# Second routing stage without the shared expert's product, and token ranks from one scan and three products

## The chip, the cores and the metric

The kernel runs on one NeuronCore of a Trainium2 chip. The engines have names of their own in the profile: PE multiplies matrices (PEld is its weight load, which overlaps it), DVE is the vector engine, ACT the scalar engine, POOL the GpSimd engine, SP the engine that issues most of the transfers. The metric is the device time of one launch in microseconds (us); lower is better. Before the change it is 2295.71 us, the median of three runs (2295.21 to 2298.41).

## The reference

Two layers, each an attention over a context and a mixture of eight experts, work on 2048 tokens of width 256. The change touches the two mixtures and what ends the second one:

```python
# layer 0: one expert per token
route = jax.nn.softmax(logits, axis=1)              # logits = x @ router_w + router_b
for e in range(num_experts):
    y = jax.nn.silu(a) * g @ w2[e]                  # a, g = split(x @ w1[e])
    out = jnp.where((max_ind == e)[:, None], y, out)
out = out * max_prob
# layer 1: two experts per token, a shared expert, a normalization
topk_w, topk_idx = jax.lax.top_k(probs, TOP_K)      # probs = softmax(flat @ gate_W)
out = 0.5 * jax.nn.gelu(flat @ shared_W + shared_b, approximate=False)
for e in range(n_exp):
    h = jax.nn.gelu(flat @ W1[e] + b1[e], approximate=False)
    out = out + combine[:, e:e + 1] * (h @ W2[e] + b2[e])
out = (out - mean) * jax.lax.rsqrt(var + LN_EPS) * gamma + beta
```

All tensors are float32, and each of these multiplications stands in the trace as two records of TensorE.

## The kernel before, in words

Each layer is a chain of blocks: projection, attention, `route`, `experts`, and after the second layer `combine`. A block holds one instruction list per engine, in the order in which the code writes it; engines meet only through semaphores inside a block, and at the end of a block all five meet in a barrier. Nothing is reordered by a scheduler. "First" and "second" routing or expert stage below mean layer 0 and layer 1.

`route` works through four chunks of 512 tokens. The orders of PE and ACT are two hand-written tables, `PE_ROUTE` and `ACT_ROUTE`, of steps and chunk numbers:
- N (ACT, DVE): normalize the chunk. T: PE transposes it, ACT copies it out of the accumulator into a ring `xnT` of two buffers. S: PE multiplies it with the gate's weights.
- `choose` (DVE) takes the best experts of each token and builds `onehot`, a table of 0 and 1 by assignment and expert (32 columns in layer 0, 64 in layer 1). `gates` (DVE, after step E, an exponential on ACT) makes the weights of the experts.
- N on PE is `number`: the rank of each token within its expert. One product with a triangular matrix counts within a tile of 128 tokens, then one product with ones for each earlier tile of the chunk (three in layer 0, seven in layer 1), then one for each earlier chunk. `place` (DVE) waits for it and turns ranks into row numbers. DVE's order is choose, gates, place of a chunk, then the normalization of the chunk after the next.
- `scatter` (POOL) sends 4 (layer 0) or 8 (layer 1) groups of 128 rows per chunk to DRAM by these numbers, and in layer 1 a `copy` of the next chunk's rows stands between two scatters.
- Sh, in layer 1 alone: PE multiplies the chunk with the shared expert's weights (`share`, two products of 256 columns and one bias product for each of 4 tiles), ACT copies the result out. After the last chunk ACT does one Gelu and DVE one halving over all 4096 columns; SP then writes these 2 MB to `acc` in DRAM, to which the experts' results are added.
- After the last chunk four products sum up the experts' totals, and `name` (DVE) works out which expert owns each tile of 128 rows. SP waits for that and loads the first two tiles' expert weights (`load_up`, 2 MB a tile in layer 0, 1 MB in layer 1); the second-layer weights `w2` were issued earlier on the same queue.

`experts` goes through 23 tiles of 128 rows (layer 0) or 39 (layer 1). SP loads a tile's rows, PE transposes them (`turn`), DVE copies them out (`turn_out`), PE multiplies with the first weights (`rise`, 32 or 64 records), ACT and DVE apply the activation, PE multiplies with the second (`fall`, 16 records), DVE scales the result (`out`), and POOL adds it into `acc` with an indirect DMA, one at a time. SP loads the weights of tile t as soon as `rise(t-2)` has ended. `combine` reads `acc` back in four pieces of 512 KB, normalizes on DVE and writes the output.

Of the kernel before, what the change touches and what calls it, by code (L numbers as in the profile page):

```python
# [15 lines left out]
P = 128  # L16
# [1292 lines left out]
def load_up(sp, b, io, l, t):  # L1309
# [6 lines left out]
PE_ROUTE = (("T", 0), ("S", 0), ("T", 1), ("S", 1), ("N", 0), ("Sh", 0), ("T", 2), ("N", 1), ("S", 2), ("Sh", 1),  # L1316
            ("T", 3), ("N", 2), ("S", 3), ("Sh", 2), ("N", 3), ("Sh", 3))


ACT_ROUTE = (("N", 0), ("T", 0), ("N", 1), ("T", 1), ("E", 0), ("N", 2), ("T", 2), ("E", 1), ("Sh", 0), ("N", 3),  # L1320
             ("T", 3), ("E", 2), ("Sh", 1), ("E", 3), ("Sh", 2), ("Sh", 3))


def route(nc, b, io, l):
# [5 lines left out]
    b.used = 0  # L1330
    xall = b.carve([P, top * NT, ROW])
    xnT = [b.xnT, b.carve([P, DC, QC])]
    shared = b.carve([P, NT, D])
    gate_w = b.carve([P, DC, E])
    gate_b = b.carve([1, E])
    shared_w = b.carve([P, DC, D])
    shared_b = b.carve([1, D])
# [3 lines left out]
    onehot = b.carve([P, NCH, A, E])  # L1341
    part = b.carve([P, NCH, E])
    hits = b.carve([P, A, E])
# [18 lines left out]
    loaded, turned, copied, logit, chain, onehots, parted, ranked, numbered, twin, placed = (b.sem(n + x) for x in (  # L1362
        "loaded", "turned", "copied", "logit", "chain", "onehots", "parted", "ranked", "numbered", "twin", "placed"))
    shifted, exped, gated, shares, shared_out, active, halved, totals, named, initial, sent = (b.sem(n + x) for x in (
        "shifted", "exped", "gated", "shares", "shared_out", "active", "halved", "totals", "named", "initial",
        "sent"))
    SPARE = b.bank[7][:, E:E + E]
    rows = [xall[:, r * NT:(r + 1) * NT, :] for r in range(top)]
    LOADS = 16 * (5 if l == 0 else 6)
# [13 lines left out]
    with nc.Block() as block:  # L1383
        @block.sync
        def _(sp):
# [4 lines left out]
            if l == 0:  # L1390
                sp.dma_start(gate_b, io["gate_bias"].rearrange("(a n) -> a n", a=1)).then_inc(loaded, 16)
                sp.dma_start(b.acc[0][0:S, :].rearrange("(t p) d -> p t d", p=P), b.x[:, :, :]).then_inc(initial, 16)
            else:
                sp.dma_start(shared_w, io["shared_w"].rearrange("(c p) n -> p c n", p=P)).then_inc(loaded, 16)
                sp.dma_start(shared_b, io["shared_b"].rearrange("(a n) -> a n", a=1)).then_inc(loaded, 16)
# [11 lines left out]
        def _(act):  # L1407
            act.preload_act_table_set(LN_EXP)

            def copy_turned(c):  # L1410
                for kk in range(DC):
                    act.wait_ge(turned, DC * c + kk + 1)
                    if c >= 2:
                        act.wait_ge(logit, c - 1)
                        if l == 1:
                            act.wait_ge(shares, 2 * (c - 1))
                    act.activation(xnT[c % 2][:, kk, :], b.bank[kk][:, :], ACT.Copy).then_inc(copied, 1)

            def shared_copy(c):

                for half in range(2):
                    act.wait_ge(shares, 2 * c + half + 1)
                    act.activation(shared[:, c * TC + 2 * half:c * TC + 2 * half + 2, :],
                                   b.bank[4 + half].rearrange("p (j d) -> p j d", j=2), ACT.Copy
                                   ).then_inc(shared_out, 1)
# [6 lines left out]
            run = {"N": lambda c: norm_scalar(act, b, c, s), "T": copy_turned, "E": gate_exp, "Sh": shared_copy}  # L1432
            for step, c in ACT_ROUTE:
                if l == 1 or step != "Sh":
                    run[step](c)
            if l == 1:
# [536 lines left out]
```

## Time and profile before

| what | value |
|---|---|
| median of three runs | 2295.71 us (2295.21 to 2298.41) |
| the profiled execution's own time | 2295.66 us |
| its span | 2293.9 us |
| PE, DVE, ACT, POOL busy | 91%, 58%, 53%, 27% of the span |
| mean granted TensorE clock | 0.923 of full speed |
| first routing stage, to the first transposition of the first expert stage | 734.3 to 802.9 us |
| second routing stage, likewise | 1851.6 to 1968.9 us |
| last block (`combine`) | from 2266.7 us |

A row of the timeline gives the start and the time of one or several merged instructions, the engine, the line of the code and the operation, and in brackets the idle time of that engine just before it and what ended it. "SPq" is an instruction that issues a transfer; its time is that of issuing, not of the transfer.

### The profile page before, as it was taken

How to read it: one execution, taken by the hardware profiler on the slowest of the kernel's cores; microseconds unless marked ns; L12 is line 12 of the kernel's file. 1: busy time of each engine (PE TensorE's matmuls, PEld its weight loads, DVE VectorE, ACT ScalarE, POOL GpSimd, SP SyncE). 2: the span in 40 equal slices, each digit the busy share in tenths (PEclk: the TensorE clock that was granted, in tenths of full speed). 3: DMA queues.
4: the chain of work that ended last, by engine and by line, in shares of the span. 5: the costliest groups of instructions: out<-in, count | busy, mean ns of one | idle time of the engine just before them, and what ended most of it. 6: DMA issues, size and time to landing. Idle time of an engine off the chain costs nothing. (4 is left out here: it accounts for less than half of the span.)

```text
span 2293.9 us, 34642 instructions
## 1 busy us (share of the span) xinstructions
PE 2076.7 (91%) x12848; PEld 1072.9 (47%) x12848; DVE 1331.1 (58%) x2170; ACT 1222.6 (53%) x1714; POOL 624.9 (27%) x305
## 2 busy tenths in 40 slices
PE   7799999999998599996669999999999889699993
PEld 5322322322323499995413333333333256599993
DVE  6588888888886322223677887887877341111114
ACT  4499889899896111111307766766767721233331
POOL 2466666666563201111310000000000024222221
PEclk9899999999999599998759999999999965799997
DMA  8512121212111756664610000000000051566663
GB/s 257 177 60 80 48 94 51 90 45 93 49 49 43 256 170 233 216 212 131 163 42 8 8 15 8 15 8 9 14 8 1 1 190 56 175 184 184 183 184 103
DMA packets 116239, 224.40 MB, mean 98 GB/s; under 512 B 15369, under 2 KB 81802, under 8 KB 110058
## 3 DMA queue, kind: packets, MB, share of 16 engines
q1 hardware_dynamic: 100058, 203.13, 26.5%
q0 software_dynamic: 11232, 14.47, 3.6%
q10 hardware_dynamic: 4784, 4.59, 0.6%
q8 instruction: 104, 1.70, 0.3%
q14 instruction: 61, 0.50, 0.1%
HBM read 153.30 MB, written 68.34 MB: 97 GB/s over the span
## 5 line engine op out<-in xcount | busy, mean ns | idle before, releaser
L975 DVE TENSOR_SCALAR arena<-psum 128x1024 f32<-128x1024 f32 x416 | 493.0, 1220 | 118.4 <-PE psum L939 118.4
L1270 ACT ACTIVATE arena<-psum 128x512 f32<-128x512 f32 x832 | 435.2, 602 | 232.1 <-PE psum L1178 231.6
L1205 DVE TENSOR_REDUCE arena<-psum 128x1 f32<-128x802 f32 (+1 forms) x512 | 481.8, 986 | 126.3 <-PE psum L1148 124.7
L842 POOL TENSOR_TENSOR arena<-arena 128x2048 f32<-128x2048 f32 x112 | 402.6, 3600 | 229.3 <-DVE arena L975 229.3
L891 PE MATMUL psum<-arena 128*32 128x512 f32 x3328 | 400.8, 598 | 2.7 <-ACT arena L1006 2.5
L1006 ACT ACTIVATE arena<-arena 128x2048 f32<-128x2048 f32 x208 | 383.7, 1896 | 1.0 <-POOL arena L842 1.0
L1716 PE MATMUL psum<-arena 128*128 128x128 f32 x2720 | 318.1, 277 | 4.3 <-DVE arena L1796 3.5
L1716 PEld LDWEIGHTS psum<-arena 128*128 128x128 f32 x2720 | 317.1, 194 | 8.8 <-issue 4.6
L1148 PE MATMUL psum<-arena 99*128 99x512 bf16 (+2 forms) x1024 | 275.2, 352 | 30.6 <-DVE arena L1205 16.0
L1178 PE MATMUL psum<-arena 102*128 102x512 bf16 x832 | 268.6, 387 | 5.0 <-ACT arena L1270 3.1
L939 PE MATMUL psum<-arena 96*128 96x512 bf16 x832 | 225.2, 385 | 11.0 <-DMA arena<-q_parts 9.9
L1757 POOL DMA_INDIRECT acc<-arena x62 | 96.4, 1555 | 482.0 <-DVE arena L1822 281.7
L1729 PE MATMUL psum<-arena 128*128 x992 | 224.1, 379 | 0.3 <-issue 0.3
L1000 ACT ACTIVATE arena<-arena 128x2048 f32<-128x2048 f32 x96 | 183.5, 1912 | 74.5 <-DVE arena L975 67.3
L697 PE MATMUL psum<-arena 128*32 128x512 f32 x1664 | 222.9, 608 | 0.1
L1148 PEld LDWEIGHTS psum<-arena 99*128 99x128 bf16 x1024 | 78.9, 99 | 269.5 <-DVE arena L1205 189.9
L1787 ACT ACTIVATE arena<-psum,arena 128x128 f32<-128x128 f32 x312 | 89.4, 368 | 210.6 <-PE psum L1716 210.6
L1729 PEld LDWEIGHTS psum<-arena 128*128 128x128 f32 x992 | 183.8, 190 | 23.1 <-issue 0.6
L1516 POOL IOTA arena<- 128x16 f32 x3 | 0.4, 159 | 702.6 <-POOLq L1085 688.0
L891 PEld LDWEIGHTS psum<-arena 128*32 128x32 f32 x3328 | 87.7, 108 | 221.3 <-issue 193.2
L939 PEld LDWEIGHTS psum<-arena 96*128 96x128 bf16 x832 | 64.4, 98 | 230.0 <-issue 135.9
L1780 ACT ACTIVATE arena<-psum 128x512 f32<-128x512 f32 x46 | 27.5, 597 | 228.4 <-PE psum L1716 228.4
(183 smaller groups left out, 1365.2 us busy)
## 6 DMA issues: line engine op xcount, KB each, us to landing
arena<-in_w SPq DMA_DIRECT2D x55, 1024.0 KB, 5.0
arena<-in_w SPq DMA_DIRECT2D x23, 2048.0 KB, 7.7
sorted_in<-xnT SPq DMA_DIRECT2D x64, 512.0 KB, 5.1
arena<-q_parts SPq DMA_DIRECT2D x192, 64.0 KB, 2.2
arena<-k_parts SPq DMA_DIRECT2D x24, 416.0 KB, 8.0
arena<-sorted_in SPq DMA_DIRECT2D x62, 129.0 KB, 2.1
q_parts<-arena SPq DMA_DIRECT2D x24, 256.0 KB, 2.2
k_parts<-arena SPq DMA_DIRECT2D x12, 416.0 KB, 5.6
```

What stands on the lines that cost most here:

```text
L697: mm = pe.matmul(acc[32 * j:32 * j + 32, :], b.v[:, k, h * HC:h * HC + 32], ring[:, i % nw, :], start=(k == 0), stop=(k == KT - 1))
L842: pool.tensor_tensor(unit(ering, place(c, v, NE)), p, p, ALU.mult).then_inc(squared_pool, 1)
L891: mm = pe.matmul(ACC[g % 2][32 * j:32 * j + 32, :], b.v[:, k, h * HC:h * HC + 32], unit(ring, at)[:, j * QC:(j + 1) * QC], start=False, st ...
L939: mm = pe.matmul(pair(i)[:, QC * (u % 2):QC * (u % 2 + 1)], b.ks[0:ROW_MASK, g * HG + j, k * P:(k + 1) * P], q[0:ROW_MASK, (g % 2) * HG + ...
L975: dve.tensor_scalar(unit(pring, place(c, v, NN))[:, 2 * QC * (i % 2):2 * QC * (i % 2 + 1)], pair(i), 1.0, 1.0, ALU.add, ALU.max).then_inc( ...
L1006: act.activation(e, e, ACT.Abs_reciprocal_sqrt).then_inc(exped, 1)
L1148: mm = pe.matmul(slot[k][:, at - lo:to - lo], q[0:ROW_MAX, h, t * P:(t + 1) * P], b.ks[0:ROW_MAX, h, at:to], start=True, stop=True)
L1178: pe.matmul(b.bank[i % NS1][:, :], b.ks[0:ROWS_ALL, h, k * P:(k + 1) * P], q[0:ROWS_ALL, h, :], start=True, stop=True).then_inc(scored, 1)
L1205: dve.tensor_reduce(mx2[:, m // 2, m % 2:m % 2 + 1], slot[k][:, 0:hi - lo], AX.X, ALU.max).then_inc(mread, 1)
L1270: act.activation(ring[:, i % NW, :], b.bank[i % NS1][:, :], ACT.Exp).then_inc(exped, 1)
L1716: mm = pe.matmul(bank[:, m * P:(m + 1) * P], b.w1[k][:, kk, at:at + P], xT[k][:, kk, :], start=(kk == 0), stop=(kk == DC - 1))
L1729: mm = pe.matmul(b.bank[4 + k][:, 0:D], h[k][:, m, :], b.w2all[:, bass.ds(e, 1), m, :].rearrange("p a n -> p (a n)"), start=(m == 0), stop ...
```

## The change

- The step Sh leaves both tables. The ring `xnT` gets four buffers in the second layer, so that all four transposed chunks are kept. The shared expert's weights, its bias (now spread over all partitions, twice side by side) and its result stay in SBUF through the second expert stage.
- The second expert stage begins with `share` on PE: for each chunk, 8 products of 256 columns into two of the eight accumulator banks, without a bias product. DVE adds the bias while it copies each bank out, ACT applies Gelu chunk by chunk, DVE halves chunk by chunk, and POOL issues four transfers of 512 KB to `acc`. PE waits for all eight copies before `turn(0)`; POOL waits for its four transfers before the first tile's result is added.
- `number` has two or three products instead of up to eleven: one with `above` (the triangular matrix minus ones), one with ones over `carry`, a running sum over chunks, and one with ones over `upto`, a running sum within the chunk that one scan on DVE makes. The order of `onehot` is turned (expert before assignment), so that the scan runs over the assignments of one expert. The totals need one product instead of four.
- `combine`'s four reads of `acc` move to the end of the second expert stage on SP, behind a wait for the last addition.

The first listing is PE's order in the second routing stage of before, from the third transposition (L1448) to the fourth: ranks of a chunk (L1491 to L1499), gate product (L1467), shared product (L1480, L1482).

```order
L1448 MATMUL psum<-ident,arena 128x128 x8
L1491 MATMUL psum<-arena,tri 128x64
L1493 MATMUL psum<-arena,ones 128x56
L1493 MATMUL psum<-arena,ones 128x48
L1493 MATMUL psum<-arena,ones 128x40
L1493 MATMUL psum<-arena,ones 128x32
L1493 MATMUL psum<-arena,ones 128x24
L1493 MATMUL psum<-arena,ones 128x16
L1493 MATMUL psum<-arena,ones 128x8
L1499 MATMUL psum<-arena,ones 128x64
L1467 MATMUL psum<-arena,xnT 128x8 x8
L1480 MATMUL psum<-arena 128x256 x2
```

Behind the last row of it five rows like it and four bias products follow before the next transposition. The next listing is the same stretch now, through the fourth transposition (L1443) and its gate product (L1462).

```order
L1443 MATMUL psum<-ident,arena 128x128 x8
L1475 MATMUL psum<-arena 128x64
L1478 MATMUL psum<-arena,ones 128x64
L1482 MATMUL psum<-arena,ones 128x64
L1462 MATMUL psum<-arena 128x8 x8
L1443 MATMUL psum<-ident,arena 128x128 x8
L1475 MATMUL psum<-arena 128x64
L1478 MATMUL psum<-arena,ones 128x64
L1482 MATMUL psum<-arena,ones 128x64
L1462 MATMUL psum<-arena 128x8 x8
```

The ranks of a chunk are three products instead of nine here, and the transposition of the next chunk stands right behind the gate product. The next listing is PE's end of the second routing stage now and the beginning of the second expert stage: the last ranks, the totals (L1490), two branches at the block's border, the shared product (L1739), `turn(0)` (L1696) and `rise(0)` (L1714).

```order
L1475 MATMUL psum<-arena 128x64
L1478 MATMUL psum<-arena,ones 128x64
L1482 MATMUL psum<-arena,ones 128x64
L1490 MATMUL psum<-arena,ones 128x8
L1392 UNCONDITIONAL_BRANCH
L1689 UNCONDITIONAL_BRANCH
L1739 MATMUL psum<-arena,xnT 128x256 x8
L1739 MATMUL psum<-arena 128x256 x24
L1696 MATMUL psum<-ident,arena 128x128 x2
L1714 MATMUL psum<-arena 128x128 x16
```

All 32 products of the shared expert now stand in one row behind the border. The last listing is POOL's beginning of the second expert stage now: four plain transfers (L1768) ahead of the first addition into `acc` (L1776); before, the addition stood first.

```order
L1392 UNCONDITIONAL_BRANCH
L1757 UNCONDITIONAL_BRANCH
L1768 DMA acc<-arena 128x4x256 x4
L1776 DMA acc<-arena 2176x256
L1761 TENSOR_TENSOR x_res<-x_res,arena 128x1024
```

The write of `acc` moved from one issue on SP's queue in the routing stage (L1402) to four on POOL's queue in the expert stage.

```diff
-PE_ROUTE = (("T", 0), ("S", 0), ("T", 1), ("S", 1), ("N", 0), ("Sh", 0), ("T", 2), ("N", 1), ("S", 2), ("Sh", 1),
...
+PE_ROUTE = (("T", 0), ("S", 0), ("T", 1), ("S", 1), ("N", 0), ("T", 2), ("N", 1), ("S", 2), ("T", 3), ("N", 2),
+            ("S", 3), ("N", 3))
...
+    xnT = [b.xnT] + [b.carve([P, DC, QC]) for _ in range(3 if l else 1)]
...
-            if l == 1:
-                sp.wait_ge(halved, 1)
-                sp.dma_start(b.acc[1][0:S, :].rearrange("(t p) d -> p t d", p=P), shared).then_inc(initial, 16)
-            sp.wait_ge(initial, 16)
+            if l == 0:
+                sp.wait_ge(b.initial, 16)
...
-                pe.matmul(out, b.tri[:, :], onehot[:, c], start=True, stop=False)
-                for a in range(A - 1):
-                    mm = pe.matmul(out[:, a + 1:A, :], b.ones[:, :],
...
-                for o in range(c):
...
+                pe.matmul(out, above, onehot[:, c].rearrange("p e a -> p (e a)"), start=True, stop=False)
+                if c >= 1:
+                    pe.wait_ge(carried, c)
+                    pe.matmul(out.rearrange("p (e a) -> p e a", a=A), b.ones[:, :],
...
+                pe.wait_ge(summed, c + 1)
+                pe.matmul(out, b.ones[:, :], upto.rearrange("p e a -> p (e a)"), start=False, stop=True
+                          ).then_inc(ranked, 1)
...
-            for c in range(NCH):
-                mm = pe.matmul(SPARE, b.ones[:, :], part[:, c, :], start=(c == 0), stop=(c == NCH - 1))
+            pe.matmul(SPARE, b.ones[:, :], carry[:, NCH - 1, :], start=True, stop=True).then_inc(totals, 1)
...
-                dve.tensor_reduce(part[:, c, :], onehot[:, c].rearrange("p a e -> p e a"), AX.X, ALU.add
-                                  ).then_inc(parted, 1)
+                if c >= 1:
+                    dve.wait_ge(ranked, c)
+                dve.tensor_tensor_scan(upto.rearrange("p e a -> p (e a)"), open_sum.rearrange("p e a -> p (e a)"),
+                                       onehot[:, c].rearrange("p e a -> p (e a)"), 0.0, ALU.mult, ALU.add
+                                       ).then_inc(summed, 1)
...
-            if l == 1:
-                dve.wait_ge(active, 1)
-                dve.tensor_scalar(shared[:, :, :], shared[:, :, :], 0.5, None, ALU.mult).then_inc(halved, 1)
...
+                sp.wait_ge(stored, 16 * T)
+                for c in range(NCH):
+                    sp.dma_start(b.mixed[:, c * TC:(c + 1) * TC, :],
+                                 b.acc[1][c * QC:(c + 1) * QC, :].rearrange("(t p) d -> p t d", p=P)
+                                 ).then_inc(b.mixed_in[c], 16)
...
+            def share(c):
+
+                for half in range(2):
+                    bank = b.bank[2 * c + half]
+                    for j in range(2 * half, 2 * half + 2):
+                        out = bank[:, (j % 2) * D:(j % 2 + 1) * D]
+                        for kk in range(DC):
+                            mm = pe.matmul(out, b.xnTs[c][:, kk, j * P:(j + 1) * P], b.shared_w[:, kk, :],
+                                           start=(kk == 0), stop=(kk == DC - 1))
+                    mm.then_inc(shares, 1)
+
+            if l == 1:
+                for c in range(NCH):
+                    share(c)
+                pe.wait_ge(shared_out, 2 * NCH)
...
+                for c in range(NCH):
+                    pool.wait_ge(halved, c + 1)
+                    pool.dma_start(b.acc[1][c * QC:(c + 1) * QC, :].rearrange("(t p) d -> p t d", p=P),
+                                   b.shared[:, c * TC:(c + 1) * TC, :]).then_inc(b.initial, 16)
+                pool.wait_ge(b.initial, 16 * NCH)
...
+                        dve.tensor_tensor(b.shared[:, c * TC + 2 * half:c * TC + 2 * half + 2, :],
+                                          b.bank[2 * c + half].rearrange("p (j d) -> p j d", j=2), b.shared_b,
+                                          ALU.add).then_inc(shared_out, 1)
+            turn_out(0)
+            if l == 1:
                 dve.wait_ge(b.bias_in, 32)
-            turn_out(0)
+                for c in range(NCH):
+                    x = b.shared[:, c * TC:(c + 1) * TC, :]
+                    dve.wait_ge(shared_active, c + 1)
+                    dve.tensor_scalar(x, x, 0.5, None, ALU.mult).then_inc(halved, 1)
```

## Rows read from the trace of the kernel before

**Rows 1.** Windows: busy PE, PEld, DVE, ACT, POOL, then granted clock, DMA share, GB/s.
```profile
1851.60:1968.90 117.30, 89.33 (x276) 64.75 (x276) 33.74 (x176) 17.33 (x31) 35.28 (x38) 0.51 0.47 157
```
**Rows 2.** Timeline, end of the first routing stage: ranks, place, totals.
```profile
780.14 0.63 PE L1491 MATMUL psum<-arena,tri 128*128 128x32 f32 x2 [1.71 <-DVE arena L1574]
783.38 0.19 DVE L1596 TENSOR_TENSOR arena<-psum,arena 128x32 f32<-128x32 f32 x1 [2.73 <-PE psum L1499]
783.71 1.85 PE L1510 MATMUL psum<-arena,ones 128*128 128x8 f32 x8 [0.37 <-DVE arena L1596]
```
**Rows 3.** Timeline, border between the first routing and expert stages.
```profile
788.65 0.96 POOL L1534 DMA_INDIRECT sorted_in<-arena  x1 [0.31 <-issue]
789.43 1.59 SPq L1312 DMA_DIRECT2D arena<-in_w  x2
793.90 1.28 ACT L1780 ACT_TABLE_LOAD   x1 [13.85 <-PEq L1383]
794.62 20.56 SPq L1676 DMA_DIRECT2D arena<-sorted_in  x3
802.90 0.69 PE L1698 MATMUL psum<-ident,arena 128*128 128x128 f32 x2 [17.34 <-DMA arena<-sorted_in]
```
**Rows 4.** Timeline, second routing stage: first ranks, POOL's first round, SP's last write.
```profile
1868.85 0.67 PE L1491 MATMUL psum<-arena,tri 128*128 128x64 f32 x2
1872.45 0.23 DVE L1596 TENSOR_TENSOR arena<-psum,arena 128x64 f32<-128x64 f32 x1 [6.37 <-PE psum L1493]
1873.99 1.05 POOL L1534 DMA_INDIRECT sorted_in<-arena  x1 [11.05 <-DVE arena L1600]
1883.90 1.05 POOL L1526 COPY arena<-arena 128x1024 f32<-128x1024 f32 x1
1953.58 0.37 SPq L1402 DMA_DIRECT2D acc<-arena  x1
```
**Rows 5.** Timeline, beginning of the second expert stage on PE.
```profile
1968.91 0.69 PE L1698 MATMUL psum<-ident,arena 128*128 128x128 f32 x2 [21.52 <-DMA arena<-sorted_in]
1970.28 5.30 PE L1716 MATMUL psum<-arena 128*128 128x128 f32 x32 [0.68 <-DVE arena L1796]
1985.28 3.84 PE L1716 MATMUL psum<-arena 128*128 128x128 f32 x32 [0.81 <-DMA arena<-in_w]
```
**Rows 6.** Windows where the granted clock rises in the two expert stages.
```profile
809.00:810.00 1.00, 1.00 (x9) 1.00 (x8) 0.00 (x0) 0.00 (x0) 0.00 (x0) 0.77 0.00 0
1973.25:1974.00 0.75, 0.75 (x8) 0.75 (x8) 0.00 (x0) 0.06 (x1) 0.00 (x0) 0.90 0.00 0
```
**Rows 7.** Timeline, single operations like those that the change adds or moves.
```profile
852.81 0.69 DVE L1804 TENSOR_TENSOR arena<-arena,psum 128x512 f32<-128x512 f32 x1 [3.46 <-ACT arena L1780]
1947.54 3.62 ACT L1438 ACTIVATE arena<-arena 128x4096 f32<-128x4096 f32 x1
1948.08 0.18 DVE L1612 TENSOR_TENSOR_SCAN arena<-ones,arena 128x8 f32<-128x8 f32 x1
1951.26 2.29 DVE L1639 TENSOR_SCALAR arena<-arena 128x4096 f32<-128x4096 f32 x1 [0.45 <-ACT arena L1438]
2249.77 7.07 PE L1729 MATMUL psum<-arena 128*128 x32
```
**Rows 8.** DMA issues: count, KB each, median us from issue to landing.
```profile
arena<-sorted_in SPq DMA_DIRECT2D x62, 129.0 KB, 2.1
acc<-x_res SPq DMA_DIRECT2D x1, 2048.0 KB, 8.6
acc<-arena SPq DMA_DIRECT2D x1, 2048.0 KB, 12.1
```
**Rows 9.** Timeline, last addition and the beginning of the last block.
```profile
2259.20 1.55 POOL L1757 DMA_INDIRECT acc<-arena  x1 [3.00 <-DMA acc<-arena]
2266.66 2.04 SPq L1871 DMA_DIRECT2D arena<-acc  x4
2270.55 5.49 DVE L1894 BATCH_NORM_STATS2 arena<-arena 128x6 f32<-128x256 f32 x16 [13.18 <-DMA arena<-acc]
```

More of the change, by code:

```diff
@@ L1361, in route @@
     s = norm_sems(b, n)
[L1362 to L1366, printed above, removed]
+    NT_RING = len(xnT)
+    loaded, turned, copied, logit, chain, onehots, carried, ranked, numbered, twin, placed = (b.sem(n + x) for x in (
+        "loaded", "turned", "copied", "logit", "chain", "onehots", "carried", "ranked", "numbered", "twin", "placed"))
+    shifted, exped, gated, totals, named, sent = (b.sem(n + x) for x in (
+        "shifted", "exped", "gated", "totals", "named", "sent"))
+    summed, prepared = b.sem(n + "summed"), b.sem(n + "prepared")
+    b.initial = b.sem(n + "initial")
     SPARE = b.bank[7][:, E:E + E]
     rows = [xall[:, r * NT:(r + 1) * NT, :] for r in range(top)]
-    LOADS = 16 * (5 if l == 0 else 6)
+    LOADS = 16 * (5 if l == 0 else 7)
     def of_chunk(c):
@@ L1412, in copy_turned @@
                     act.wait_ge(turned, DC * c + kk + 1)
-                    if c >= 2:
-                        act.wait_ge(logit, c - 1)
-                        if l == 1:
[L1416 to L1425, printed above, removed]
+                    if c >= NT_RING:
+                        act.wait_ge(logit, c - NT_RING + 1)
+                    act.activation(xnT[c % NT_RING][:, kk, :], b.bank[kk][:, :], ACT.Copy).then_inc(copied, 1)
             def gate_exp(c):
@@ L1470, in score @@
                 mm.then_inc(logit, 1)
-            def share(c):
-                for half in range(2):
-                    if c >= 1:
-                        pe.wait_ge(shared_out, 2 * (c - 1) + half + 1)
-                    for j in range(2 * half, 2 * half + 2):
-                        out = b.bank[4 + half][:, (j % 2) * D:(j % 2 + 1) * D]
-                        for kk in range(DC):
-                            pe.matmul(out, xnT[c % 2][:, kk, j * P:(j + 1) * P], shared_w[:, kk, :], start=(kk == 0),
-                                      stop=False)
-                        mm = pe.matmul(out, b.ones[0:1, :], shared_b, start=False, stop=True)
-                    mm.then_inc(shares, 1)
             def number(c):
+                if c == 0:
+                    pe.wait_ge(prepared, 3)
                 pe.wait_ge(onehots, c + 1)
@@ L1629, in _ @@
             dve.wait_ge(loaded, LOADS)
+            dve.wait_ge(prepared, 3)
             for c in range(NCH):
@@ L1659, in experts @@
         b.after_experts = b.used
+        b.mixed = b.shared
+        b.mixed_in = [b.sem(f"c{l}_mixed_in{c}") for c in range(NCH)]
     n = f"e{l}_"
@@ L1732, in fall @@
                 mm.then_inc(down, 1)
+            def share(c):
+                for half in range(2):
+                    bank = b.bank[2 * c + half]
[9 more added lines that the diff above has]
+                pe.wait_ge(shared_out, 2 * NCH)
             turn(0)
@@ L1855, in combine @@
     b.used = b.after_experts
[L1856 removed]
+    mixed, mixed_in = b.mixed, b.mixed_in
     xn = b.carve([P, NT, D])
@@ L1865, in combine @@
         "stat", "chain", "root", "shifted", "final", "written"))
-    mixed_in = [b.sem(f"{n}mixed_in{c}") for c in range(NCH)]
     with nc.Block() as block:
```

97 lines of the change are left out of this document (52 added, 45 removed).

## The prediction

> **What bounds the kernel now.** I read the page's slices of busy time first, to find the stretches where PE is not full, then the windows and the timeline there. PE carries most of the span, and the two places where the change works are the weak ones. In the second routing stage PE is busy for 89 of 117 us, but at a granted clock of 0.51, the lower of its two levels (1.2 GHz of 2.4) [rows 1]. There PE is the bound by order, not by work that the ranks need: DVE waits 6.37 us for the first ranks, which stand behind a gate product and seven products with ones [rows 4], and the later chunks' ranks stand behind the shared product. Then comes a stretch without PE: the 2 MB write of the shared result is issued at 1953.58, and PE starts at 1968.91 after 21.5 us idle [rows 4, 5]. In the first routing stage the same waits are small, but at its end they add up: the last ranks, the totals, the naming of the tiles, and only then the weights of the first two tiles, behind which the first rows land (8.3 us from issue to PE's start, where the median of such a load is 2.1) [rows 2, 3, 8]. The end of the kernel is a chain too: last addition, 7.5 us until SP reads `acc` back, 3.9 us until DVE starts [rows 9].
>
> **First routing stage.** A record of such a product costs 0.23 us here: 8 records of the totals take 1.85, and the 14 records of the last ranks 3.24 (780.14 to 783.38) [rows 2]. The last three chunks' ranks fall to 6 records from 10, 12 and 14, the first chunk's to 4 from 8, the totals to 2 from 8. Through the order of DVE (place, then the next normalization) these shorten one chain. Chunk 0: 4 x 0.225 = 0.9. Chunk 1: 0.9 + 0.9, but `gates` waits for ACT until about 0.2 before, so 1.6. Chunk 2: 1.6 + 6 x 0.23 less 0.15 for the same wait = 2.85. Chunk 3 follows the gate product of PE (3.0 earlier) and gains 8 x 0.23: 4.8. Totals: 6 x 0.23 = 1.4 more, so the naming and the weights come 6.2 earlier. The added scan and the addition on DVE (0.18 for 8 columns [rows 7], so 0.2 to 0.4 for 32 or 64, and an addition of 0.2) run while PE makes the first of the three products; were they on the path, they would cost 0.5 a chunk, 2 a stage. POOL's last scatter moves by 4.8, so the barrier too. What lands last before PE's start is the rows behind the weights, so I take 6.2; if the barrier set it, 4.8.
>
> **Second routing stage.** Its first ranks go from 16 records in 3.60 us to 4: 12 x 0.225 = 2.7 earlier, so POOL's first scatter starts at 1871.3 instead of 1873.99 [rows 4]. From there no later chunk waits for PE. One product stage after another, without the shared product, chunk 1 is placed by 1879.7, chunk 2 by 1888.7, chunk 3 by 1895.4 (normalization, transposition, ranks and gates in the durations of chunk 1). POOL needs longer: eight issues and a copy take 1873.99 to 1883.90 + 1.05 + 0.3 = 11.25, eight without a copy 10.1 [rows 4]. So the rounds start at 1871.3, 1882.6, 1893.8 and 1903.9; the last issue starts 8.95 later, at 1912.9. **POOL becomes the bound of this stage.** From the last scatter's issue to the first instruction behind the border it is 793.90 - 788.65 = 5.25 [rows 3]; the next stage begins at 1918.1. The weights of its tiles, issued at about 1900 once the tiles are named, have landed by then.
>
> **Beginning of the second expert stage.** Nothing covers the shared product here, so it is paid in full: 32 products, 64 records of 256 columns. At the upper clock 32 such records take 7.07 [rows 7], so 14.1. The clock rose 4.5 us after PE's start in this stage of before (in the window from 1973.25) and 6.5 in the first expert stage [rows 3, 5, 6]; at half clock half of that time is lost, 2.25 to 3.25; I take 2.5, so 16.6. Then the last copy of a bank, 0.69 like the product of the same shape [rows 7], with hand-over 0.8; `turn(0)` and its copy, 1.37 at the lower clock [rows 5], 1.05 at the upper; `rise(0)` 3.84 instead of 5.30 [rows 5]. So `rise(0)` ends at 1918.1 + 16.6 + 0.8 + 1.05 + 3.84 = 1940.4; before it ended at 1970.28 + 5.30 = 1975.6. That is 35.2 earlier. The loads of the first rows hide under the product. ACT's Gelus (a quarter of 3.62 each) follow the copies, and DVE's halvings (a quarter of 2.29 each [rows 7]) stand between the copies of `turn(0)` and `turn(1)`, where DVE has 3.84 us of PE's work to spare for 2.6.
>
> What is new is that POOL writes `acc`, 2 MB, in the first tiles, from 1937 on. The trace has no plain transfer on POOL's queue. From below, such a write took 8.6 us on SP's queue [rows 8]; from above, POOL issues 128 rows in 1.26 (a round's eight in 10.1), so 2048 rows in 20.2, and with some 3 us of landing 23. `acc` is thus ready between 1946 and 1960. The first addition is due at 1950, and later ones have slack: POOL's cycle of issue and landing is some 5 us, a tile's 7.3, and DVE runs three tiles ahead before it must wait. PE can only feel the write through the weights of tile 2, which are due 8.9 us after `rise(0)` and came 0.81 late already [rows 5]. Together with 2 MB of weights the old write took 12.1 instead of 8.6 [rows 8], so traffic beside it costs some 3.5 per 2 MB; part of the write will be gone. I take 1.5 more wait, with bounds from -0.8 (the old wait vanishes) to +6.
>
> What the Trainium skill states on such a write: "DMA: Bandwidth & Descriptors" (Anatomy of one DMA — SWDGE (gpsimd) path) gives a transfer issued by GpSimd 2.0 us plus its bytes at 436 GB/s, by estimate 3.2 us for each of the four; by it `acc` would be ready at about 1946 and the extra wait near 0, 2251 in all. The Trainium skill's "SBUF — State Buffer" (SBUF: two separate sides) speaks against the change: it says that GpSimd can't write the descriptors of its transfers while DVE runs an operation that takes the port pair the two share, and DVE's four halvings come just then; no run here shows one beside the other yet, and by estimate from that page the write would be at most 2.6 us later, inside the bounds above.
>
> **End.** SP now waits for the last addition itself. The one before it lets POOL go on at 2259.20; I put the last landing 3.8 after its issue, at 2263.0. SP issues there instead of at 2266.66, and the first piece lands 3.9 later, as before [rows 9], at 2266.9; the border ends at about 2266.6. So DVE starts 3.5 earlier. If SP's four issues (2.04 [rows 9]) delayed the border by their length, 1.7 would be left.
>
> **Sum.** The profiled execution took 2295.66 (span 2293.9 and 1.76 around it), as good as the median 2295.71. 2295.66 - 6.2 - 35.2 + 1.5 - 3.5 = **2252.3**.
>
> **Rivals.** (a) The transfers of the first tiles cost PE 6 us and the end gives only 1.7: 2258.6. For it speaks that tile 2's weights came late before; against it that 3 MB in 12 us is not much beside what this queue moved at the border. (b) The clock stays low through the whole shared product: 64 records take 28.3 instead of 16.6, 2264. For it: PE has been idle for some 20 us; against: it had been so before too, and the clock rose after 4.5. (c) Slower than before: the waits between the shared product and the first tiles keep the clock at its lower level in the expert tiles. A tile's 32 and 16 records (3.84 + 3.5) would take 7.3 us more; from six tiles on the 43.4 gained are gone, and with all 39 the time is 2537. Against it: both expert stages reached the upper level while PE worked without a break, and a wait of 0.81 did not lower it (3.84 for 32 records just behind it). (d) The change does not do what it says in the first stage: the scan and its waits sit on DVE's path and eat 2 us in each routing stage; in the second it would be hidden by POOL, so 2254.3, inside the forecast's own range.
>
> **How the numbers follow.** Forecast, with (d): 0.70, own range 2248 to 2257 (the bounds 4.8 and 6.7 for the first stage, 1 us on the clock, -0.8 to 3 on the weights). (a) 0.16, (b) 0.06, (c) 0.02; 0.06 for more than I see, 2246 and below or between the cases. The range 2246 to 2264 holds the forecast and (a) and ends at (b). A change of 0.2% (4.6 us) is about what can be told from none here. Faster 0.97, same 0.01, slower 0.02.
>
> **What would show it.** In the profile after: the second routing stage's rounds of scatters on POOL follow each other without a wait for DVE from 1882 on; the shared product at some 1918, 64 records in 16 to 17 us with the clock rising within; PE's wait for the weights of tile 2 at 0 to 4 us; PE's first expert work in layer 0 at 796.7; the first statistics of the last block 3.5 us after the point where they would have been with the rest shifted alone. Wrong would be: gaps on POOL between the rounds, a clock of 0.50 at the end of the shared product, or a wait of DVE or PE for the first additions.

## The result and the profile after

The changed kernel takes 2259.83 us (median of four runs, 2259.45 to 2260.89) beside 2295.81 for the kernel before: a ratio of 0.9842 (95% interval 0.9825 to 0.9859), 36.0 us less. 2252.3 was predicted, with a range of 2246 to 2264. The profiled executions have spans of 2293.9 and 2258.1. Their difference of 35.8 by stages:

| stretch | before | after | difference | predicted |
|---|---|---|---|---|
| start of the launch to the first routing (code unchanged) | 734.31 | 736.94 | +2.6 | 0 |
| first routing to PE's first expert work | 68.59 | 62.93 | -5.7 | -6.2 |
| first expert stage, then projection and attention of layer 1 | 1048.7 | 1047.2 | -1.5 | 0 |
| second routing to the end of `rise(0)` | 123.97 | 90.98 | -33.0 | -35.2 |
| end of `rise(0)` to the start of `rise(2)` | 9.70 | 14.69 | +5.0 | +1.5 |
| `rise(2)` to the last addition | 273.92 | 273.74 | -0.2 | 0 |
| last addition to the end | 34.7 | 31.6 | -3.1 | -3.5 |

Windows of the profile after, columns as in [rows 1]: the second routing, then the shared product with `rise(0)`.
```profile
1847.10:1915.70 68.60, 26.97 (x120) 25.40 (x120) 33.93 (x179) 8.09 (x22) 36.16 (x41) 0.52 0.75 239
1915.70:1938.10 22.40, 20.97 (x100) 17.97 (x100) 8.56 (x13) 6.65 (x9) 3.08 (x4) 0.88 0.15 44
```
The routing was 117.3 us long with 89 of PE; now POOL is its busiest engine and PE has 27.

Timeline of the profile after, end of the first routing and its border, answering to [rows 2, 3].
```profile
781.75 0.57 PE L1490 MATMUL psum<-arena,ones 128*128 128x8 f32 x2 [0.38 <-DVE arena L1589]
786.18 1.59 SPq L1312 DMA_DIRECT2D arena<-in_w  x2
786.68 0.96 POOL L1517 DMA_INDIRECT sorted_in<-arena  x1 [0.30 <-issue]
795.83 1.28 ACT L1803 ACT_TABLE_LOAD   x1 [16.05 <-PEq L1392]
799.87 0.69 PE L1696 MATMUL psum<-ident,arena 128*128 128x128 f32 x2 [17.55 <-DMA arena<-sorted_in]
```
From the routing's start the weights are issued after 49.2 us (before 55.1) and the last scatter after 49.7 (54.3). The weights now go out just before the last scatter, not behind it: the border comes 9.15 us after that scatter (before 5.25), and PE starts 4.0 behind the border (before 9.0).

Timeline of the profile after, second routing, answering to [rows 4]: first gate product, a copy between POOL's rounds, the last scatter.
```profile
1856.29 3.55 PE L1462 MATMUL psum<-arena,xnT 128*128 128x8 f32 x16 [2.15 <-DMA arena<-in_shared_b]
1868.48 1.05 POOL L1517 DMA_INDIRECT sorted_in<-arena  x1 [10.06 <-DVE arena L1593]
1878.41 1.05 POOL L1509 COPY arena<-arena 128x1024 f32<-128x1024 f32 x1
1879.62 0.98 POOL L1517 DMA_INDIRECT sorted_in<-arena  x1 [0.16 <-POOL arena L1509]
1909.99 0.96 POOL L1517 DMA_INDIRECT sorted_in<-arena  x1 [0.30 <-issue]
```
Between its rounds POOL waits for nobody but itself. The first row shows a wait that was not foreseen, for the spread bias of the shared expert.

PE's timeline of the profile after, beginning of the second expert stage, answering to [rows 5].
```profile
1915.73 6.33 PE L1739 MATMUL psum<-arena,xnT 128*128 128x256 f32 x16 [21.95 <-PEq L1392]
1921.90 10.52 PE L1739 MATMUL psum<-arena 128*128 128x256 f32 x48
1934.26 3.81 PE L1714 MATMUL psum<-arena 128*128 128x128 f32 x32 [0.61 <-DVE arena L1819]
1945.86 0.69 PE L1696 MATMUL psum<-ident,arena 128*128 128x128 f32 x2 [3.15 <-DMA arena<-sorted_in]
1946.71 6.21 PE L1727 MATMUL psum<-arena 128*128 x16 [0.17 <-issue]
1952.76 3.73 PE L1714 MATMUL psum<-arena 128*128 128x128 f32 x32
1956.55 3.62 PE L1727 MATMUL psum<-arena 128*128 x16
```
The product takes 16.7 us. Then PE stops for 3.15 us at `turn(2)`, for that tile's rows, and `fall(0)` (L1727) takes 6.21 where the next one takes 3.62. In the profile before, `turn(2)` came without a wait and `fall(0)` took 3.72:
```profile
1980.05 0.38 PE L1698 MATMUL psum<-ident,arena 128*128 128x128 f32 x2
1980.75 3.72 PE L1729 MATMUL psum<-arena 128*128 x16 [0.32 <-issue]
```
Other engines there, profile after:
```profile
1935.02 3.48 POOL L1768 DMA_DIRECT2D acc<-arena  x4 [24.07 <-DVE arena L1874]
1938.99 0.35 SPq L1669 DMA_DIRECT2D arena<-sorted_in  x1
```
The rows of tile 2 are issued 4 us behind the first of POOL's writes. Windows of this stretch (clock and DMA share are the third- and second-last columns):
```profile
1942.00:1944.00 2.00, 0.70 (x7) 0.51 (x5) 0.00 (x0) 1.35 (x5) 0.00 (x0) 1.00 0.97 238
1946.00:1948.00 2.00, 1.83 (x5) 1.26 (x6) 0.42 (x1) 0.00 (x0) 0.00 (x0) 0.50 1.03 403
1950.00:1952.00 2.00, 2.00 (x7) 1.61 (x6) 0.00 (x0) 0.00 (x0) 0.00 (x0) 0.55 0.05 18
1952.00:1954.00 2.00, 2.00 (x17) 1.90 (x16) 0.83 (x4) 0.00 (x0) 0.00 (x0) 1.00 0.00 0
```
The DMA engines are full, and the granted clock falls from 2.4 to 1.2 GHz with PE's stop.

Timeline of the end, answering to [rows 9].
```profile
2226.50 1.55 POOL L1776 DMA_INDIRECT acc<-arena  x1 [2.92 <-DMA acc<-arena]
2230.42 2.03 SPq L1685 DMA_DIRECT2D arena<-acc  x4
2234.45 5.86 DVE L1923 BATCH_NORM_STATS2 arena<-arena 128x6 f32<-128x256 f32 x16 [9.70 <-PEq L1662]
```

### The profile page after: what moved, and what is told of

The parts are those of the page before. It is cut to its first block and busy times, and to the rows that moved or that the text cites. A ratio compares the mean times of both kernels' runs of the same rounds, so it can differ in the third digit from the quotient of the medians.

```text
span 2258.1 us, 34435 instructions
## 1 busy us (share of the span) xinstructions
PE 2025.0 (90%) x12728; PEld 1039.7 (46%) x12728; DVE 1340.5 (59%) x2189; ACT 1218.7 (54%) x1709; POOL 629.9 (28%) x315
## 5 line engine op out<-in xcount | busy, mean ns | idle before, releaser
L1714 PE MATMUL psum<-arena 128*128 128x128 f32 x2720 | 315.8, 276 | 3.4 <-DVE arena L1819 3.4
L1714 PEld LDWEIGHTS psum<-arena 128*128 128x128 f32 x2720 | 314.9, 193 | 7.4 <-issue 4.4
L1727 PE MATMUL psum<-arena 128*128 x992 | 226.6, 382 | 0.2 <-issue 0.2
L1000 ACT ACTIVATE arena<-arena 128x2048 f32<-128x2048 f32 x96 | 183.5, 1911 | 75.1 <-DVE arena L975 68.2
L1776 POOL DMA_INDIRECT acc<-arena x62 | 96.5, 1557 | 453.3 <-DVE arena L1845 253.2
L1727 PEld LDWEIGHTS psum<-arena 128*128 128x128 f32 x992 | 185.6, 192 | 23.8 <-issue 0.6
```

Of the source, the lines that this page charges most:

```text
L1714: mm = pe.matmul(bank[:, m * P:(m + 1) * P], b.w1[k][:, kk, at:at + P], xT[k][:, kk, :], start=(kk == 0), stop=(kk == DC - 1))
L1727: mm = pe.matmul(b.bank[4 + k][:, 0:D], h[k][:, m, :], b.w2all[:, bass.ds(e, 1), m, :].rearrange("p a n -> p (a n)"), start=(m == 0), stop ...
```

## The experiments

Each is an edit of the changed kernel unless the text says otherwise. "A" is the first routing's start to PE's first expert work, "B" the second routing's start to its last scatter, "C" to its border, "D" the end of `rise(0)` to `rise(2)`, "E" the second routing's start to the end of the span; all from the profiled executions. The border is the first instruction of the next block. In most kernels that is ACT loading a table; where no such load stands there in the second routing (before, counting alone, and the last three rows) it is SP's first load, which comes 0.7 us behind the table load in the others.

| kernel | time us | ratio (95%) | A | B | C | D | E |
|---|---|---|---|---|---|---|---|
| before | 2295.8 | 1 | 68.6 | 91.9 | 115.3 | 9.7 | 442.3 |
| changed | 2259.8 | 0.984 (0.983-0.986) | 62.9 | 62.9 | 68.6 | 14.7 | 411.0 |
| changed, again | 2258.6 | 0.984 (0.983-0.986) | 63.0 | 62.3 | 68.2 | 14.8 | 410.9 |
| counting alone | 2277.3 | 0.991 (0.990-0.993) | 63.0 | 80.5 | 102.4 | 8.1 | 429.1 |
| product moved alone | 2270.3 | 0.989 (0.988-0.991) | 69.0 | 66.5 | 75.7 | 11.1 | 414.0 |
| rows of 4 tiles first | 2254.9 | 0.982 (0.980-0.983) | 63.1 | 62.4 | 68.4 | 9.9 | 405.9 |
| halving early | 2252.8 | 0.982 (0.980-0.983) | 63.3 | 62.4 | 68.0 | 9.6 | 405.5 |
| loads on own semaphore | 2257.6 | 0.983 (0.982-0.985) | 63.0 | 61.6 | 67.4 | 13.8 | 407.5 |
| rows copied on ACT | 2254.3 | 0.982 (0.980-0.983) | 62.9 | 60.8 | 66.5 | 13.8 | 407.4 |
| second up weights late | 2255.2 | 0.982 (0.981-0.984) | 61.0 | 62.4 | 68.0 | 14.8 | 410.5 |
| up weights behind scatters | 2262.4 | 0.985 (0.983-0.987) | 66.5 | 63.4 | 69.1 | 14.6 | 410.8 |
| product in the routing's end | 2244.1 | 0.977 (0.976-0.979) | 63.0 | 62.9 | 71.0 | 9.4 | 395.9 |
| the same, four edits more | 2239.2 | 0.975 (0.973-0.977) | 61.8 | 60.0 | 69.1 | 8.2 | 392.2 |
| the same, writes by POOL later | 2242.8 | 0.977 (0.975-0.978) | 63.3 | 60.0 | 66.7 | 9.9 | 390.9 |

**The changed kernel again.**

> The changed kernel once more, on the chip and beside the kernels of this call. If the 2.6 us by which its first routing began later, in code that the change doesn't touch, belong to the change, it begins again at 736.5 to 737.5 and the time is 2259 to 2261; if they are the scatter of single executions, it begins somewhere between 734 and 739 and the time is between 2256 and 2261.

Its first routing starts at 734.28, within 0.1 of before, and over all the kernels it starts between 734.3 and 739.3 in code that is the same. So the +2.6 is chance, and a difference of 2 to 3 us between two times here can be chance too; the stages tell more. The time outside the span, too, was between 1.8 and 2.8.

**Why tile 2's rows came late: two edits.**
```diff
-            for t in range(2):
+            FIRST = 4 if l == 1 else 2
+            for t in range(FIRST):
                 load_rows(t)
```


> The changed kernel, with the rows of the second expert stage's tiles 2 and 3 loaded at the stage's start behind those of tiles 0 and 1, so that they are not on the way while POOL writes the 2 MB of halved shared results. Theory 1: tile 2's rows were the last thing that PE waited for (3.15 us), and the idle time dropped the clock for fall(0) (6.21 in place of 3.72): both go, stretch from the end of rise(0) to rise(2) about 9.7 to 10.5 instead of 14.7, time about 2255. Theory 2: whatever is loaded during those writes comes late, and tile 2's weights (issued 1940.8, landed 1948.4) take the place of the rows: stretch 13 to 14.7, time 2258 to 2260.

PE's timeline with these rows loaded first (line numbers shift by 2):
```profile
1942.36 3.62 PE L1729 MATMUL psum<-arena 128*128 x16
1947.58 3.84 PE L1716 MATMUL psum<-arena 128*128 128x128 f32 x32 [1.61 <-DMA arena<-in_w]
```
There is no wait for rows, `fall(0)` takes 3.62, then PE waits 1.61 us for the weights: D 9.9, theory 1. The other edit leaves the loads where they are and moves the writes.
```diff
                                           ALU.add).then_inc(shared_out, 1)
+                    if c >= 1:
+                        halve(c - 1)
```


> The changed kernel, with DVE halving each chunk of shared results between its copies from PSUM, one chunk behind, instead of all four after the copies of rise(0)'s first tile: POOL's four writes of 512 KB start some 10 us earlier. Theory 1 (tile 2's rows are late because they share the DMA engines with those writes): the writes are over when the rows are issued, rows land in about 2 to 3.6 us instead of 6.8, no stop of PE before fall(0), time about 2255. Theory 2 (the rows are late for another reason, as the queue that they stand in, or the weights beside them): the wait stays at about 3 us and the time at 2260. A third way: the halving delays DVE's copies out of the banks, so the shared product takes longer than 16.7 us by up to the 2.3 of one halving, and the gain shrinks to 2 to 3 us.

POOL's and PE's timelines of this kernel:
```profile
1924.97 0.81 POOL L1768 DMA_DIRECT2D acc<-arena  x1 [16.37 <-DVE arena L1864]
1933.40 0.75 POOL L1768 DMA_DIRECT2D acc<-arena  x1 [0.79 <-DVE arena L1864]
```
```profile
1941.53 3.72 PE L1727 MATMUL psum<-arena 128*128 x16 [0.42 <-issue]
1945.47 3.84 PE L1714 MATMUL psum<-arena 128*128 128x128 f32 x32 [0.23 <-DMA arena<-in_w]
```
The rows are issued in the same place and the writes start 10 us sooner: D 9.6, theory 1, and the product takes 17.0 (16.7 in the changed kernel). So the rows were late because of the writes beside them. The wait for the weights of tile 2, which the prediction had in view, is 0.2 to 1.6 us in these two kernels; it was 0.81 before.

**The two parts of the change, each alone.** To the kernel before, only the new counting was added:

> The kernel before with the new counting alone (scan, carries, one product for the ranks); the shared expert's product, its Gelu and its halving stay in the second routing. Theory 1: the second routing of before is bound by PE's queue, so the 60 records that the new counting saves there are worth 60 x 0.2225 = 13.4 us, and the first routing gives the 5.7 that it gave in the changed kernel: about 2276 us, second routing about 104 us where before has 117. Theory 2: in the second routing only the shared product stood on the path, and the counting lay beside POOL's and DVE's work: second routing still about 117, time about 2290.

Theory 1: C falls by 12.9, and the border is still 21.9 behind the last scatter, for the shared product's end and its write. Then the kernel before with the product moved and the old counting. This kernel has the move of `combine`'s reads too, which the one above has not, and its old counting is 42 products in the second routing, where the text below says 33:

> The kernel before with the shared expert's product moved into the second expert stage alone; ranks and totals are still counted by the old 33 products (14 more records for each of the later chunks' ranks than the scan needs). The counting alone gave 17.8 us (2277.3 against 2295.1). Theory 1 (the parts add): this one gives the rest of the 36, about 17 to 18: 2277 to 2278. Theory 2 (in the second routing both parts shorten the same queue of PE, and without the product PE has room for the old counting): the second routing is as short as in the changed kernel, only the first routing's 5.7 is missing, 2264 to 2266.

Neither theory: the time is 24.9 less than before, between the two. PE with room left loses only 3.6 to 4.2 us of B to the old counting. But the totals come later, so the weights of the first tiles do, and now they meet the last scatters. Timelines of SP, POOL and PE in this kernel:
```profile
1914.20 1.66 SPq L1312 DMA_DIRECT2D arena<-in_w  x2
1918.10 0.96 POOL L1511 DMA_INDIRECT sorted_in<-arena  x1 [0.30 <-issue]
1927.27 5.89 PE L1722 MATMUL psum<-arena,xnT 128*128 128x256 f32 x16 [17.74 <-PEq L1388]
1955.92 0.44 PE L1679 MATMUL psum<-ident,arena 128*128 128x128 f32 x2 [2.11 <-DMA arena<-sorted_in]
1956.69 3.72 PE L1710 MATMUL psum<-arena 128*128 x16 [0.34 <-issue]
```
The border comes 9.1 after the last scatter, in the changed kernel 5.7 (there the weights are issued 11.5 ahead of it). PE waits for the rows of tile 2 here too, but 2.11 us: `fall(0)` keeps 3.72, the clock did not fall. Why this wait is a microsecond shorter, with the rows issued 4.0 behind the first write as in the changed kernel, stays open. The sum of the single gains, 17.8 + 24.9, is 6.7 more than the 36.0 of both; by A and E, which leave out the scatter of the other stretches, it is 18.8 + 27.8 against 36.9. Of this excess 5.2 stands in D.

**What bounds the second routing now.**
```diff
-    LOADS = 16 * (5 if l == 0 else 7)
+    LOADS = 16 * (5 if l == 0 else 4)
```
(The shared expert's three loads count on a semaphore that SP alone waits for, at the end of the block.)

> The changed kernel, with the loads of the shared expert's weights and bias on a semaphore of their own, so that the first gate product of the second routing no longer waits for them (2.15 us there). Theory 1: the routing starts earlier by the whole net wait of about 1.5 us and all that follows keeps its distance: second routing 89.5 instead of 91.0, time about 2258.3. Theory 2: POOL or DVE, which have work of their own at the start, bound the rounds, and the gate product starts earlier for nothing: 91.0 and 2259.8.

PE's first gate product in this kernel:
```profile
1857.65 3.58 PE L1465 MATMUL psum<-arena,xnT 128*128 128x8 f32 x16 [0.69 <-ACT xnT L1427]
```
B is 0.8 to 1.3 shorter than in the two profiles of the changed kernel: of the 1.5 us by which the wait fell (0.69, for ACT, in place of 2.15) half or more came through, but the time (2254.2 to 2261.2) can't tell it. E falls by 3.4 to 3.5, more than B. The rest stands behind the border, where the edit changes nothing: the first 16 records of the shared product took 5.24 instead of 6.33, because the granted clock rose 3.1 us after PE's first record there and 5.3 us in the profile after, and `fall(0)` took 5.40 instead of 6.21. These 1.9 us are chance as far as the runs show. Windows around that rise, the profile after first, then this kernel:
```profile
1921.00:1921.50 0.50, 0.50 (x4) 0.45 (x3) 0.00 (x0) 0.00 (x0) 0.00 (x0) 0.92 0.32 92
1920.00:1920.50 0.50, 0.50 (x3) 0.41 (x2) 0.00 (x0) 0.00 (x0) 0.00 (x0) 0.57 0.66 167
```
Then the step `copy` went from POOL to ACT:
```diff
-                    pool.tensor_copy(rows[1][:, of_chunk(c), 0:D], rows[0][:, of_chunk(c), 0:D]).then_inc(twin, 1)
+                    act.activation(rows[1][:, of_chunk(c), 0:D], rows[0][:, of_chunk(c), 0:D], ACT.Copy).then_inc(twin, 1)
```


> The changed kernel, with the copy of each chunk's normalized rows in the second routing moved from POOL to ACT (behind its exponentials). Theory 1: POOL's rounds of scatters, one behind the other, set the pace of the second routing, and two or more copies of about 1.2 us stand in them: last scatter 2.4 to 3.5 us earlier, time about 2257. Theory 2: PE and DVE give the ranks just in time and POOL would wait: last scatter within 0.5 us of the changed kernel's.

B is 1.5 to 2.1 shorter, most of two copies: POOL's chain is the bound, as predicted. The time falls by 5.5 and E by 3.5 to 3.7; beyond B it is again the clock in the shared product and in `fall(0)` (5.70 and 5.40), and what lies ahead of the second routing.

**The first border.** The second tile's up weights later, in the expert stage behind the first rows:
```diff
-            for t in range(2):
+            for t in range(1 if l == 0 else 2):
                 load_up(sp, b, io, l, t)
```


> The changed kernel, with the second tile's up weights of layer 0 (2 MB) issued behind the first rows in the expert stage, instead of behind the first tile's in the routing. Theory 1: in the first routing the last scatters landed late because 4 MB of weights shared the DMA engines with them: the border comes 5.3 us after the last scatter is issued instead of 9.15, and PE's first expert work starts 3 to 4 us earlier: about 2256. Theory 2: the scatters are late by themselves (they are many descriptors): border and time unchanged. Theory 3: they come sooner, but then the second tile's weights are late and PE stops at rise(1) for what was won: border earlier, time 2259 to 2262.

Both tiles' weights later:
```diff
             sp.wait_ge(named, 2)
+            if l == 0:
+                sp.wait_ge(sent, 16 * NCH * A)
```


> The changed kernel, with layer 0's two sets of up weights (4 MB) issued only when all scatters of the first routing have landed, instead of 0.5 us before the last scatter is issued. If the long way from the last scatter to the border (8.4 to 9.4 us in all kernels with the early issue, 5.25 in the kernel before, which issued the weights behind it) comes from the weights on the same DMA engines, the border comes 5.2 to 5.7 us after the last scatter, and the first tile's rows, now behind the weights, take about 9 us as in the kernel before: PE starts 63 to 65 us after the routing's start where the changed kernel took 62.9, time 2258 to 2262. Rival: the scatters land late by themselves, border still 8.4 or later, and PE starts 2 to 4 us later than in the changed kernel.

Timeline of the second of these, POOL, SP, ACT, PE:
```profile
786.62 0.96 POOL L1519 DMA_INDIRECT sorted_in<-arena  x1 [0.30 <-issue]
790.22 1.60 SPq L1312 DMA_DIRECT2D arena<-in_w  x2
792.33 1.28 ACT L1805 ACT_TABLE_LOAD   x1 [12.59 <-PEq L1392]
803.37 0.69 PE L1698 MATMUL psum<-ident,arena 128*128 128x128 f32 x2 [21.11 <-DMA arena<-sorted_in]
```
With the weights behind the scatters the border comes 5.7 us after the last scatter, and PE starts 11.0 from there, 3.5 later than in the changed kernel. With 2 MB instead of 4 beside the scatters the border comes after 8.4, and A falls by 2.0, none of which PE lost again at the second tile. So the weights make the scatters late, and halving them helps the border by less than I expected. From the issue of the weights to PE's start it is 13.5 us in the kernel before, 13.7 in the changed one and 13.2 with the weights behind the scatters, but 11.7 with 2 MB: with 4 MB the order only decides what is late.

**Further.** PE is idle for 22 us at the end of the second routing (the first row of PE above), with all the inputs of the shared product at hand. The product went there, with Gelu and halving behind it and SP writing `acc`; `experts` no longer has any of this:
```diff
+    BANKS = [4, 5, 0, 1, 2, 3, 4, 5]
...
+            if l == 1:
+                for c in range(NCH):
+                    share(c)
```


> The changed kernel, with the shared expert's product moved once more: PE does it at the end of the second routing, between the totals and the border, where PE stood idle for 22 us; its Gelu and halving run there as well, and SP writes the four results to the accumulator there. Theory 1: the 16.7 us of the product leave the path, and so does the contention with tile 2's rows (5 us): about 2238 to 2242. Theory 2: DVE's copies and halvings stand in the way of POOL's last rounds, or the 2 MB of writes delay the last scatters as the weights did in the first routing: border 3 to 6 us later, about 2243 to 2247.

POOL's last scatter, SP's first load behind the border and PE's timeline in this kernel:
```profile
1910.35 1.33 POOL L1548 DMA_INDIRECT sorted_in<-arena  x1 [0.30 <-issue]
1918.52 1.49 SPq L1716 DMA_DIRECT2D arena<-sorted_in  x2
1893.50 5.67 PE L1515 MATMUL psum<-arena,xnT 128*128 128x256 f32 x16
1920.73 0.69 PE L1743 MATMUL psum<-ident,arena 128*128 128x128 f32 x2 [11.20 <-DMA arena<-sorted_in]
1922.03 6.76 PE L1761 MATMUL psum<-arena 128*128 128x128 f32 x32 [0.61 <-DVE arena L1843]
```
By its time, 2244.1, this is theory 2, though the border comes less late than that theory had it. It is the kernel with early halving that this compares with, since D is short in both: E falls by 9.6, not by the 17.1 from SP's first load behind the border to `turn(0)`. Given back are 1.8 at the border (that load comes 8.2 after the last scatter instead of 6.3), 2.2 in which the first rows are no longer hidden under the product, and 3.0 in `rise(0)` (6.76 instead of 3.81), which begins at the lower clock after 11.2 us of idle PE. 17.1 - 7.0 = 10.1.

> The one before (shared product in the idle end of the second routing) together with the four single edits: rows of tiles 0 to 3 of the second expert stage loaded at its start, the shared expert's loads on their own semaphore, the copies of rows on ACT, and layer 0's second up weights behind the first rows. If the gains add: 1.5 (loads) + 2.4 (copies) + 3 to 4 (weights of layer 0) below the one before, about 2231 to 2236. If POOL's rounds and the border are what counts, and the single edits have shown nothing: the same as the one before, 2238 to 2245.

With 2239.2 this is the fastest kernel here, 20.6 below the changed one and 56 below before, but it is 4.9 below the one before it and not the 7 to 8 that adding the gains gave. The stages hold these 4.9: B is 2.9 shorter (loads and copies), D 1.2, A 1.2 (weights) and `rise(0)` 0.7, and 0.9 is lost at the border (9.1 after the last scatter instead of 8.2).

> The kernel with the shared product in the idle end of the second routing, its loads on their own semaphore, the copies of rows on ACT and four tiles of rows loaded at the start of the expert stage; the four writes of the halved results to the accumulator go back to POOL in the expert stage, behind the landing of those rows. Theory 1: in the two kernels before it these writes shared the DMA engines with the last scatters and made the border 2.5 to 3.4 us late: border 5.7 us after the last scatter in place of 8.2 and 9.1, time 2235 to 2237. Theory 2: the writes then delay tile 2's weights, and PE waits for those what the border gave: border 5.7, stretch to rise(2) longer by 2 to 4, time 2238 to 2241.

The border comes 6.7 after the last scatter instead of 9.1; by the same mark, SP's first load, it is 6.4 in the changed kernel, so nearly all that the writes cost there is back. But `rise(2)` waits 1.5 for weights and D is 1.7 longer: the mechanism of theory 2, with a little less lost than won, as E is 1.3 shorter. The time, 2242.8, is above both theories' ranges and overlaps with the one before (2239.8 to 2244.3, 2236.1 to 2241.9); this kernel lacks the late weights of layer 0, for which A is 1.5 longer. As a gain it is unclear.

## Why the prediction was right, and where it was off

**The sign and most of the size.** The first routing, the shared product and the end came within 0.5 us of their terms. The second routing was 2.2 short and the stretch with tile 2 3.5 worse. The sum of the four terms was -43.4; the four stretches give -36.8. The measured 2259.8 lies in the stated range but 2.8 above the forecast's own range of 2248 to 2257, 7.5 above its number, and 1.2 from rival (a). That it comes so near to (a) is in part luck: (a) had 6 for the tiles, which cost 5.0, and only 1.7 from the end, which gave 3.1; the second routing's 2.2 makes up for that.

**The step that was mis-sized: "the weights of tile 2".** It stood with +1.5 (bounds -0.8 to +6) and measured +5.0, for another load. PE could feel POOL's write through any load in those microseconds, and the prediction looked only at the one that was late before. The rows of tile 2 are 129 KB and land in 2.1 as a median [rows 8], and the prediction gave them no term; beside 2 MB of writes PE went on with them 6.9 after their issue (1938.99 to 1945.86). With the stop the clock fell, and `fall(0)` lost 2.5. Rival (a) had a price of 6 for it, for the same cause, but not the place. The two edits that separate rows and writes give 2252.8 and 2254.9, near the forecast; but there D is that of before, not 1.5 more, so that they meet the number is in part the scatter of the times. The number that I used to weigh the clock, a wait of 0.81 that did not lower it, was too short to tell of one of 3.15.

**First routing.** It gave -5.7 for -6.2. That PE's start hangs on the weights was right. "So the barrier too" was wrong: the scatters came 4.6 earlier, the barrier only 0.7, because the weights now went out ahead of the last scatter. With the same 4 MB an earlier border would have won nothing, as the run with the weights behind shows.

**Second routing.** It gave -33.0 for -35.2. POOL became the bound, its rounds followed each other, and the product's 16.7 us (16.6) came as worked out. The border took 5.7 for 5.25, and the last scatter is 1.6 later than worked out. The first gate product now waits for the spread bias (2.15 for 0.69); the run without that wait has the last scatter 0.8 to 1.3 earlier. The prediction had no term for it: the bias is two spread loads now, in front of a semaphore that the first gate product waits for.

**End.** It gave -3.1 for -3.5: SP issues 3.9 after the last addition (3.8 predicted), and DVE starts 4.0 behind that.

**The page on the halvings.** By the Trainium skill's "SBUF — State Buffer" (SBUF: two separate sides) POOL's writes could be held up by DVE's halvings. In the profile after, the first of POOL's four issues took 1.20 us beside the halvings and the other three 0.75 to 0.80; with the halvings spread out, or done before, all four took 0.75 to 0.81. So this trace shows at most 0.4 us, not the 2.6. Of the write itself: its four parts landed a median of 4.9 us after issue (3.9 to 7.9), 3.4 where they were spread out; 3.2 was the prediction's estimate. Four back to back with no halving beside them, in the last kernel above, had a median of 4.9 too. The last was issued at 1937.7, so `acc` was ready by about 1945.6, where that estimate had 1946, and no addition waited for it. The estimate's "extra wait near 0" failed with the rest: it did not count the rows.

## What to carry to other kernels

When a change moves a large write, list every load that is issued while it is under way, the small ones too: here the one that used to land easily was the one that came late. Ask of each stop of PE what it does to the clock behind it. And where two parts of a change shorten one queue, time each alone: their gains need not add.

## What the runs showed of the hardware

- A stop of PE of 2.11 us left the clock at its upper level. Six profiles have a stop of 3.14 to 3.27 us in the same place, and in each the granted clock went to 0.50, in two of them only 1 to 2 us after PE had gone on; the next 16 records took 5.40 to 6.36 us instead of 3.62.
- After the same 22 us of idle PE and at the same product, the clock rose 3.1 us after PE's first record in one profile and up to 5.9 in others; the first 16 records took 5.24 to 6.61 us.
- Indirect scatters land late beside large loads: 5.3 to 5.9 us from the last one to the border without weights just ahead of it, 8.4 to 9.4 with 2 or 4 MB of them.
- A small DVE operation took 1.62 us instead of 0.17 and ended with POOL's copy beside it (from 1878.41 for 1.05, shown above); so it did, with 1.60 to 1.64, in all eight profiles that have the changed kernel's second routing with the copies on POOL. With the copies on ACT it took 0.17. DVE in the profile after:
```profile
1877.87 1.62 DVE L178 TENSOR_TENSOR mv<-stats 128x4 f32<-128x4 f32 x1
1879.41 0.15 DVE L179 TENSOR_TENSOR mv<-stats 128x4 f32<-128x4 f32 x1
```
